# Two feed-forwards: a load moved ahead of a store, and the experts' rows split into 16-bit halves before they are transposed

## The edit

In both feed-forwards SyncE loads two chunks at the start. In iteration t it then issues the load of chunk t + 2 (once the residual of chunk t is made) and, behind it, the store of chunk t - 1. The experts take over the way of the second feed-forward: GpSimd copies a chunk's rows to 16-bit halves, TensorE transposes nine 16-bit tiles, ScalarE copies them out of PSUM in two operations; the three result tiles become one (one `y_done`, one `y_read` a chunk), and the residual is made a chunk earlier. Rows in the grouped DRAM tensors are 192 wide instead of 256 (the last 64 columns were there twice), so routing and experts use one load or store where there were two.

```diff
+def run_loads(eng, n, body):
+    body(0, 0, n > 2, False)
+    pairs = max(0, (n - 3) // 2)
+    if pairs:
+        with eng.Fori(0, pairs) as pair:
+            body(pair * 2 + 1, 1, True, True)
+            body(pair * 2 + 2, 0, True, True)
+    for t in range(2 * pairs + 1, n + 1):
+        body(t, t % 2, t + 2 < n, True)
...
 # second feed-forward, SyncE
-            def body(t, i, front, core, tail):
+            def body(t, i, front, tail):
                 j = 1 - i
                 if front:
-                    wait(sp, xres_ready, t)
-                    load(t + 1, j)
+                    sp.wait_ge(xres_ready, t + 1)
+                    load(t + 2, i)
                 if tail:
                     sp.wait_ge(h_ready, CT * t)
                     sp.dma_start(tok_view(dst_d, t - 1), hout[j][:, :, :]).then_inc(stored[j], 16)
             load(0, 0)
-            run(sp, body)
+            load(1, 1)
+            run_loads(sp, NC, body)
...
 # routing, SyncE
-                    sp.dma_start(xtok[i][:, :, 0:E], view(src_d, n)).then_inc(loaded[i], 16)
-                    sp.dma_start(xtok[i][:, :, E:256], view(src_d, n)[:, :, EA:E]).then_inc(loaded[i], 16)
+                    sp.dma_start(xtok[i][:, :, :], view(src_d, n)).then_inc(loaded[i], 16)
...
 # experts, SyncE
-                if front:
-                    here = rows_of(sp, src_d, t + 1)
-                    wait(sp, xres_ready, t)
-                    sp.dma_start(xtok[j][:, :, :].bitcast(I32), here).then_inc(loaded[j], 16)
+                if front:
+                    sp.wait_ge(xres_ready, t + 1)
+                    load(t + 2, i)
                 if tail:
                     there = rows_of(sp, dst_d, t - 1)
                     sp.wait_ge(h_ready, CT * t)
-                    sp.dma_start(there[:, :, 0:E], hout[j][:, :, :].bitcast(I32)).then_inc(stored[j], 16)
-                    sp.dma_start(there[:, :, E:256], hout[j][:, :, EA:E].bitcast(I32)).then_inc(stored[j], 16)
+                    sp.dma_start(there, hout[j][:, :, :].bitcast(I32)).then_inc(stored[j], 16)
...
 # experts, TensorE
-                    if n == 0:
-                        wait(pe, y_read, CT * t - CT + c + 1)
...
+                    if n == 0 and c == 0:
+                        wait(pe, y_read, t)
...
             def transposes(t, i):
-                pe.wait_ge(loaded[i], loads_until(t, i))
-                for a in range(2):
-                    wait(pe, xl_ready, 2 * (t - 1) + a + 1)
+                pe.wait_ge(xsp_ready, t + 1)
+                wait(pe, xs_ready, 2 * t)
+                for m in range(3):
                     for c in range(CT):
-                        ins = nc.tensor.transpose(X[a][:, c * P:c * P + P], xtok[i][:, c, a * EA:a * EA + P],
-                                                  ident[:, :])
-                    ins.then_inc(xT_done, 1)
+                        ins = nc.tensor.transpose(halves_of(X[m // 2], m % 2)[:, c * P:c * P + P],
+                                                  xsp[:, c, m * P:m * P + P], ident16[:, :])
+                    if m:
+                        ins.then_inc(xT_done, 1)
...
 # experts, VectorE: these two subtractions go
-                nc.vector.tensor_tensor(xl[i][:, :], X[0][:, :], xh[i][:, 0, :], ALU.subtract).then_inc(xl_ready, 1)
-                nc.vector.tensor_tensor(xh[i][EB:P, 1, :], X[1][EB:P, :], xh[i][EB:P, 1, :],
-                                        ALU.subtract).then_inc(xl_ready, 1)
...
 # experts, GpSimd
+            def split(t, i):
+                pool.wait_ge(loaded[i], loads_until(t, i))
+                wait(pool, xT_done, 2 * t)
+                pool.tensor_tensor(settle[:, 1:2], settle[:, 0:1], settle[:, 0:1], ALU.add)
+                pool.tensor_copy(xsp[:, :, 0:E], xtok[i][:, :, :]).then_inc(xhi_ready, 1)
+                pool.wait_ge(xhi_ready, t + 1)
+                pool.tensor_tensor(xsp[:, :, E:2 * P], xtok[i][:, :, EA:E], xsp[:, :, EA:E], ALU.subtract)
+                pool.tensor_tensor(xsp[:, :, 2 * P:3 * P], xtok[i][:, :, 0:EA], xsp[:, :, 0:EA],
+                                   ALU.subtract).then_inc(xsp_ready, 1)
...
             def body(t, i, front, core, tail):
-                if core:
-                    pool.wait_ge(loaded[i], loads_until(t, i))
-                    wait(pool, y_read, CT * (t - 1))
-                    e = expert_of(pool, t)
-                    pool.wait_ge(xT_done, 2 * t + 2)
-                    pool.tensor_tensor(xres[i][:, :, :], xtok[i][:, :, 0:E],
+                j = 1 - i
+                if front:
+                    split(t + 1, j)
                 if tail:
                     pool.wait_ge(st_ready, NS * t)
                     pool.tensor_tensor(rstd[:, :], ve[:, :], mhalf[:, :], ALU.pow).then_inc(rstd_ready, 1)
+                if front:
+                    residual(t + 1, j)
...
-    grouped = [nc.dram_tensor(f"grouped{n}", (NEXP * REGION, 256), I32, kind="Internal").ap() for n in range(2)]
+    grouped = [nc.dram_tensor(f"grouped{n}", (NEXP * REGION, E), I32, kind="Internal").ap() for n in range(2)]
```

## The program it belongs to

```
h = layernorm(h + attention0(h))
# experts: top = argmax(h @ Wg + bg); of the four experts only that of the token counts
y = gelu(h @ W1[top] + b1[top]) @ W2[top] + b2[top]          # 192 -> 768 -> 192
h = layernorm(h + y)
h = layernorm(h + attention1(h))
# second feed-forward
y = gelu(h @ w1 + b1) @ w2 + b2
  + sum_e comb[e] * (gelu(h @ w_down[e]) @ w_up[e])          # 3 experts of rank 8, two kept
h = layernorm(h + y)
```

## The kernel as it stood

| | us |
| --- | --- |
| median of 3 executions (3482.55 to 3487.35) | 3482.71 |
| profiled execution | 3481.77 |
| its span | 3480.0 |

### Its profile

The page is one execution under the profiler, slowest core; times in us unless marked ns, Lnnn a source line. Parts: engine busy times, 40 slices in busy tenths (PEclk is TensorE's granted clock), DMA queues, the critical chain, the costliest instruction groups (busy, mean ns, idle before and its releaser), DMA issues. The chain is left out here.

```text
span 3480.0 us, 117897 instructions
## 1 busy us (share of the span) xinstructions
PE 3027.6 (87%) x42770; PEld 2283.9 (66%) x42771; DVE 2419.6 (70%) x5797; ACT 2165.3 (62%) x3872; POOL 1762.7 (51%) x2405
## 2 busy tenths in 40 slices
PE   3999999999996969999588888888888888688887
PEld 2777777777775947777366666666666666466666
DVE  3777777777773446666477777777777777466666
ACT  3777777777763246666266666666666666566665
POOL 1666666666665722222355555555555555445454
PEclk9999999999995579999699999999999999899999
DMA  5111111111113632222000000000000000011111
GB/s 184 41 48 52 49 47 52 49 47 52 51 32 102 189 89 70 71 71 69 17 19 16 20 16 16 16 20 16 16 16 20 17 16 17 23 41 41 47 41 44
DMA packets 168169, 162.15 MB, mean 47 GB/s; under 512 B 57422, under 2 KB 152497, under 8 KB 167441
## 3 DMA queue, kind: packets, MB, share of 16 engines
q1 hardware_dynamic: 140174, 129.41, 12.6%
q0 software_dynamic: 14992, 25.98, 2.4%
q10 hardware_dynamic: 12915, 5.56, 0.6%
HBM read 101.78 MB, written 59.13 MB: 46 GB/s over the span
## 5 line engine op out<-in xcount | busy, mean ns | idle before, releaser
L684 DVE TENSOR_REDUCE a_nmax<-a_F 69x2 f16<-69x786 f32 (+3 forms) x1152 | 1104.5, 979 | 353.0 <-PE a_F L487 201.3
L588 ACT ACTIVATE a_p<-a_S 128x788 f32<-128x788 f32 (+2 forms) x1152 | 884.8, 821 | 243.6 <-PE a_S L443 235.9
L397 PE MATMUL a_F<-a_xs,sb_attn_hi 128*128 128x197 f16 x2313 | 420.9, 266 | 12.0 <-DVE a_nmax L684 5.0
L748 POOL TENSOR_TENSOR a_settle<-a_settle 1x1 f32<-1x1 f32 x577 | 105.5, 183 | 637.2 <-DVE a_otok L698 255.0
L458 PE MATMUL a_F<-a_p,a_v 128*32 128x197 f32 (+1 forms) x6144 | 359.7, 350 | 0.2 <-DVE a_xtok L651 0.2
L397 PE MATMUL a_F<-a_xs,sb_attn_lo 128*128 128x197 f16 x1542 | 355.0, 265 | 0.0
L487 PE MATMUL a_F<-a_kq 32*128 32x197 f16 (+1 forms) x1536 | 210.7, 269 | 92.8 <-DVE a_nmax L684 62.0
L397 PEld LDWEIGHTS a_F<-a_xs,sb_attn_hi 128*128 128x128 f16 x2313 | 234.5, 103 | 67.2 <-issue 30.2
L821 POOL TENSOR_SCALAR a_h<-a_r,a_mv,a_rstd 128x192 f32<-128x192 f32 (+1 forms) x256 | 266.5, 1042 | 0.1
L809 POOL TENSOR_TENSOR a_xres<-a_xtok,sb_bo 128x384 f32<-128x384 f32 x128 | 128.4, 1003 | 246.5 <-DVE a_r L705 246.5
L487 PEld LDWEIGHTS a_F<-a_kq 32*128 32x128 f16 (+1 forms) x1536 | 82.1, 99 | 254.3 <-DVE a_nmax L684 134.2
(11 more groups left out here) (245 smaller groups left out, 8718.4 us busy)
## 6 DMA issues: line engine op xcount, KB each, us to landing
a_patch<-xp SPq DMA_DIRECT2D x64, 591.0 KB, 3.8
x_xtok<-grouped SPq DMA_DIRECT2D x36, 384.0 KB, 3.3
h<-a_h SPq DMA_DIRECT2D x128, 96.0 KB
grouped<-x_h SPq DMA_DIRECT2D x36, 288.0 KB, 2.3
rt_xtok<-h SPq DMA_DIRECT2D x33, 288.0 KB, 3.1
f_xtok<-h SPq DMA_DIRECT2D x33, 288.0 KB, 3.0
out<-f_h SPq DMA_DIRECT2D x33, 288.0 KB, 2.4
h<-a_h SPq DMA_DIRECT2D x128, 51.8 KB
```

Of the source, the lines that this page charges most:

```text
L397: ins = nc.tensor.matmul(out, l, rr, start=n == 0, stop=n == len(pairs) - 1, skip_group_check=True)
L588: ins = nc.scalar.activation(probs[(k * U + idx) % SETS][kt][0:m, :, :], S[0:m, :, kt * NT:kt * NT + NT], ACT.Exp, scale=scale)
L684: ins = nc.vector.tensor_reduce(out=dst, in_=src, op=ALU.max, axis=AX.X, negate=True)
```

## Expected

The prediction took TensorE's stop at each next chunk's transposition, behind load and split, as the bound; gains of 27 (second feed-forward) + 20 (experts) + 2 (routing, gathering) = 49 us gave 3434 us, 8 in 10 between 3408 and 3458.

## On the chip

Change in run time: +0.39%.

The changed kernel takes 3499.27 us (median of 6 executions, 3496.65 to 3500.81), the kernel before 3486.39 us beside it (median of 6): a ratio of 1.0039, 95% interval 1.0027 to 1.0050. The change made the kernel slower by 0.4%, about 13 us. The spans of the two profiled executions are 3497.1 and 3480.0 us.

What follows compares the result with a forecast made beforehand.

Steps and rivals of the forecast that it cites:

- The load leaves the path: Both feed-forwards: load issued one chunk earlier, so load and split leave the path; up to 35 and 24 us.
- The stop at the transposition: Both feed-forwards: TensorE's one pause a chunk, at the next chunk's transposition, 1.05 us (second) and 0.66 us (experts), should vanish.
- Of the 35 us of the second feed-forward, 0.8 us a chunk or 27 us stay: Second feed-forward: of 33 x 1.05 = 35 us gain, part may return in the f_lowc wait; 27 us kept as gain.
- The strongest way to the other side: GpSimd's split stretches VectorE's subtractions, f_lowc wait absorbs the stop, experts 0.4 us a chunk longer: about 3497 us; slower: 0.03.
- I keep 20 us for the experts: Experts: up to 24 us from the stop, 8 us lost to the result-tile wait, transpositions perhaps 0.1 us a chunk; 20 kept.
- The gain counted for 16-bit transpositions: Experts: nine 16-bit transpositions replacing six of 32 bits, worth perhaps 0.1 us a chunk.
- 2 us for narrower rows: Routing and gathering: moving rows of 768 instead of 1,024 bytes gains 2 us.

## Review

### Why the prediction was wrong

The forecast was 3434 us, 1.4% faster; measured was 3499 us, 0.4% slower. The main cause of the measured outcome: with the rows loaded a chunk sooner, GpSimd's split of the next chunk runs beside the VectorE operations that TensorE waits for, and holds them up. In the second feed-forward the multiplication in front of the low-rank transposition took 1.24 instead of 0.15 us and the low half of step 4 1.17 instead of 0.74 us; TensorE's wait behind them rose from 0.71 to 2.32 us a chunk. With nothing changed but one wait that moves the split behind that stretch, the kernel took 3437 us instead of 3499 us.

- *The load leaves the path.* Right. The stop at the transposition, 1.05 us a chunk in the second feed-forward and 0.66 us in the experts, is in neither stage any more.
- *Of the 35 us of the second feed-forward, 0.8 us a chunk or 27 us stay.* This is the step that failed. What comes back was priced at about 0.25 us a chunk (1.05 - 0.8), all of it through ScalarE's copies; GpSimd's split, free to start earlier and so to run beside VectorE's operations, stood at nothing in the sum (its splitting was called slack where the experts were counted, and its collision was kept as an unlikely rival). The runs showed 2.32 - 0.71 = 1.61 us a chunk of longer waiting at the low-rank transposition in its place, and a lower clock on top: the stage lost 26.9 us instead of gaining 27. With the split moved behind the low-rank transposition the stage gained 34 us, close to the 35 us that the stop was worth: the price of the removed wait was sound, and the collision, with the fall of the clock that came with it, reversed it. (33 x 0.8 is 26 and not 27 us, which hardly changes the sum.)
- *The strongest way to the other side* named this collision: the split beside VectorE's subtractions, the wait at the low-rank transposition taking up the whole stop, about 3497 us. The time agrees, but by luck, for the division is another. The prediction laid a loss of 0.4 us a chunk on the experts, and they gained 8.8 us; the second feed-forward, which it let come out even, lost 26.9 us, twice what the kernel lost; and of the two operations held up the multiplication, not a subtraction, was held up longest. The chance of 0.03 for a slower kernel was too small, for the trace of the kernel before already had a case: VectorE's low half of step 4 took 0.74 instead of 0.56 us where it began beside GpSimd's residual.
- *The granted clock.* The prediction did not count it. The kernel before kept 1.00 from 3060 to 3461 us, with pauses of TensorE of 1.1 us or less. With a pause of 2.3 us in each chunk, 10 of 29 chunks held a part at 1.2 GHz and took 15.29 instead of 13.73 us: about 16 of the 27 us. With the split moved, or cut to 8 columns, the pauses were under 0.9 us and the clock was 1.00 from 3052 to 3400 us. So the fall goes with the collision; that the pause as such brings it was not tried apart from it.
- *I keep 20 us for the experts.* Right in direction, mis-sized: 8.8 us. The wait for the load, 24 us over 36 chunks, went; but with the single result tile came one of 10.6 us over 31 chunks (0.34 us each, where 0.22 was counted), and a wait for the low half, 2.7 us over the same chunks, is new. Before that second wait the same collision stands: beside the experts' new split a low half took 0.98 instead of 0.56 us and the three normalisations 1.78 instead of 0.95 us. No run took either of the two waits away by itself. Together (10.6 + 2.7) / 31 x 36 = 15 us are given back, and 24 - 15 = 9. The gain counted for 16-bit transpositions did not show: TensorE's busy time a chunk went from 10.29 us (329.36 over 32 chunks) to 10.24 us (307.18 over 30).
- *2 us for narrower rows.* Too small for routing, which went from 162.7 to 156.0 us with narrower rows and one load where there were two (which of the two it was is not shown); the second attention, which gathers the rows, gained nothing. With the early load of the second feed-forward undone, the rest of the change made the kernel 0.33% faster (3472 against 3485 us, interval 0.2% to 0.45%).
- Left open: the second attention took 4.6 us more (1372.7 against 1368.1 us). They lie at its start, where the first store came 94.7 instead of 90.4 us after the stage's first load; TensorE's clock stayed low longer there (0.59 against 0.76 on average from 40 to 60 us into the stage). In the three other runs, whose code for this stage is that of the changed kernel, the stage took 1.7 to 2.7 us more than before (1369.8 to 1370.8 us), so a part of the 4.6 us differs from one execution to the next. What the rest is was not tried.

The Trainium skill, page "SBUF — State Buffer", section "Who interferes with whom", says that a VectorE instruction with two inputs in SBUF contends with a GpSimd instruction that reads SBUF, and that the order of issue decides which of the two blocks. On the first the traces agree: the multiplication (two inputs) ended at 3187.30 us and GpSimd's subtraction at 3187.27, the low half (two inputs) ended 0.41 us behind GpSimd's cast, while the statistics (one input) took 0.35 us each both beside the subtraction, before, and with GpSimd idle, after. On the order they do not settle it: before, a low half that began 0.06 us ahead of GpSimd's subtraction took its usual 0.56 us, but in the changed kernel the low half of step 4 began 0.10 us ahead of the cast and was held up (a GpSimd addition of one element had begun 0.03 us ahead of it).

### What to carry to other kernels

A wait that is removed also frees the engine behind it: before counting the gain, draw up when that engine will now start, and which operations of its neighbours lie there. An engine with slack can be put off at little cost, so a wait that holds its long operations away from the critical ones can be worth more than starting early; here one wait was worth 62 us (3499.27 - 3436.95), while TensorE's wait for the result tile rose from 0.22 to 0.32 us a chunk. And where a profile shows one operation of VectorE at two durations, look at what GpSimd does beside the longer one.

### What the runs showed of the hardware that was not expected

- A small operation is held up as a large one is: nine numbers a partition took 1.24 us beside GpSimd's subtraction of 576 (1.47 us) and ended 0.03 us after it.
- It is not every GpSimd instruction. GpSimd's power function over nine numbers takes 1.81 us (from 3200.33 us in the kernel before), and a low half that began in the middle of it (at 3200.70 us) took its usual 0.56 us. A cast of 24 numbers a partition, 0.58 us long against 0.65 us for one of 576, stood beside the low half and did not lengthen it (0.62 us at most, against 1.17).
- GpSimd's operation can be the one that takes longer: in the kernel before, the low half of step 2 began 0.06 us ahead of GpSimd's subtraction and took 0.56 us, while the subtraction took 1.63 us (1.28 us in the run in which the split was moved). The order of the starts alone does not tell which of the two it is, as the low half of step 4 above shows.
- Operations of VectorE with one large input can be held up too (the normalisation reads a tile and two numbers a partition): three normalisations of 128x192 took 0.95 us by themselves, 2.49 us beside the moved split, and 1.78 us in the experts beside the new split.
- TensorE's clock fell to the lower level in pairs of chunks, in ten of 29, though the pause before the low-rank transposition was 2.3 us in the first eleven chunks as well, which kept 1.00. In the four profiled executions whose pauses stayed at 1.1 us or less (the kernel before, the split moved, the split cut to 8 columns, the early load undone) it was 1.00 in the middle of the stage (3052 to 3400 us); why some chunks with the long pause kept it is open.
